# Graph attention: b of chunks 1 to 3 from the evicted y on VectorE, instead of extra columns in the projection

**Profiler page.** The page is one execution under the profiler, slowest core; times in us unless marked ns, Lnnn a source line. Parts: engine busy times, 40 slices in busy tenths (PEclk is TensorE's granted clock), DMA queues, the critical chain, the costliest instruction groups (busy, mean ns, idle before and its releaser), DMA issues.

```text
span 668.8 us, 18809 instructions; the slowest of 8 cores (666.7 to 668.8 us)
## 1 busy us (share of the span) xinstructions
PE 658.9 (99%) x7729; PEld 571.2 (85%) x7729; DVE 542.6 (81%) x1081; ACT 521.0 (78%) x912; POOL 76.0 (11%) x46
## 2 busy tenths in 40 slices
PE   7999999999999999999999999999999999999998
PEld 5666666666999999999999999999999999688864
DVE  7897799989897798798568999863899784779936
ACT  5664668887798989898659998881999788689715
POOL 0135545474000000000000000000000000000000
PEclk9999999999999999999999999999999999999999
DMA  8999998962454342433334546372666695000403
GB/s 248 324 313 329 298 282 258 333 222 102 127 159 112 95 113 79 128 88 113 103 117 122 144 131 159 110 214 59 172 180 201 198 204 192 25 3 2 127 1 125
DMA packets 30364, 105.58 MB, mean 158 GB/s; under 512 B 3382, under 2 KB 3894, under 8 KB 30152
## 3 DMA queue, kind: packets, MB, share of 16 engines
q1 hardware_dynamic: 30280, 104.39, 52.4%
HBM read 85.47 MB, written 18.91 MB: 156 GB/s over the span
## 4 chain that ended last, share of the span: by engine, by line
PE 88%; DMA 4%; DVE 4%; ACT 3%; issue 1%; SPq 0%; DVEq 0%; ACTq 0%
PE acc L717 31%; PE yb L636 15%; PE yb L638 15%; PE yb L637 15%; DMA hT<-hT_by_tile 3%; PE xT L631 2%; PE acc L631 2%; ACT m L851 2%; PE acc L700 1%; PE acc L702 1%; PE acc L701 1%; PE yb L700 1%; DMA seq_y<-x 1%; PE yb L702 1%; PE yb L701 1%
## 5 line engine op out<-in xcount | busy, mean ns | idle before, releaser
L851 ACT ACTIVATE m<-arow,bs 128x512 int8<-128x512 f32 x480 | 306.1, 710 | 30.1 <-PE acc L717 22.3
L717 PE MATMUL acc<-vals,m 128*128 128x130 f16 x3968 | 242.4, 220 | 0.2 <-DVE acc_sb L1179 0.2
L717 PEld LDWEIGHTS acc<-vals,m 128*128 128x128 fp8e4 x3968 | 234.7, 98 | 2.1 <-issue 0.5
L636 PE MATMUL yb<-wy,hT 128*128 128x260 f16 (+1 forms) x512 | 133.6, 261 | 1.6 <-DMA hT<-hT_by_tile 1.5
L637 PE MATMUL yb<-wy,hT 128*128 128x260 f16 (+1 forms) x512 | 133.5, 261 | 0.0
L638 PE MATMUL yb<-wy,hT 128*128 128x260 f16 (+1 forms) x512 | 133.5, 261 | 0.0
L636 PE MATMUL yb<-wx,hT 128*128 128x195 f16 (+1 forms) x416 | 115.6, 278 | 0.8 <-DVE wx L1033 0.6
L638 PE MATMUL yb<-wx,hT 128*128 128x195 f16 (+1 forms) x416 | 115.5, 278 | 0.0
L637 PE MATMUL yb<-wx,hT 128*128 128x195 f16 (+1 forms) x416 | 115.5, 278 | 0.0
L1163 DVE SCALAR_TENSOR_TENSOR vals<-vals,prod 128x520 f16<-128x520 f16 x128 | 83.5, 694 | 18.3 <-ACT vals L870 18.3
L870 ACT ACTIVATE vals<-prod 128x520 f16<-128x520 f32 x128 | 74.6, 633 | 7.5 <-DVE prod L1155 7.4
(11 more groups left out here) (193 smaller groups left out, 902.0 us busy)
## 6 DMA issues: line engine op xcount, KB each, us to landing
hT<-hT_by_tile SPq DMA_DIRECT2D x87, 512.0 KB, 4.5
seq_y<-x SPq DMA_DIRECT2D x31, 512.0 KB, 10.4
hT_by_tile<-hT SPq DMA_DIRECT2D x20, 512.0 KB, 7.9
m<-adj SPq DMA_DIRECT2D x12, 512.0 KB, 10.3
arow<-a_by_head SPq DMA_DIRECT2D x16, 256.0 KB, 6.5
wst<-w_out SPq DMA_DIRECT2D x8, 512.0 KB, 5.7
hT_by_tile<-prod SPq DMA_DIRECT2D x6, 512.0 KB, 9.5
hT_by_tile<-hid SPq DMA_DIRECT2D x6, 512.0 KB, 7.6
```

What stands on the lines that cost most here:

```text
L636: pe.matmul(y, left[:, 0, k, :], hi[:, k, c0:c1], start=k == 0, stop=False)
L717: i = pe.matmul(acc[:, it, m * 2 * DC:(m + 1) * 2 * DC], mask[:, j, it * P:(it + 1) * P], vals[:, u % V_SLOTS, j, m, 0:2 * DC], start=b == ...
L851: i = act.activation(m1s[m1_slot(u)][:, j, :].bitcast(I8), arow[:, h % AROW_SLOTS, :], ACT.Sign, bias=bs[:, h, b * BLK + j:b * BLK + j + 1])
```

**Old kernel.**

- time, median of 3 runs: 672.03 us (671.7 to 672.43)
- the profiled execution: 670.61 us, span of its slowest core 668.8 us
- spans of the 8 cores: 666.7 to 668.8 us
- TensorE busy: 658.9 us (99%), 7729 matmuls
- weight loads (overlap the matmuls): 571.2 us (85%)
- VectorE busy: 542.6 us (81%), 1081 instructions
- ScalarE busy: 521.0 us (78%), 912 instructions
- GpSimd busy: 76.0 us (11%)
- chain that ended last: TensorE 88%, DMA 4%, VectorE 4%, ScalarE 3%

**Task.**

```python
N, D_IN, H = 4096, 1024, 16; DH = 64
h = jnp.maximum(_layernorm(x, axis=-1), 0.0)
seq = (h @ W_seq).reshape(N, H, DH)
score1 = jnp.einsum('nhd,d->hn', seq, a1)
score2 = jnp.einsum('nhd,d->hn', seq, a2)      # this is "b"
scores = score1[:, :, None] + score2[:, None, :]
scores = jax.nn.leaky_relu(scores, negative_slope=0.2)
scores = scores + (1.0 - adj)[None, :, :] * MASK_VAL
attn = jax.nn.softmax(scores, axis=-1)
hidden = jnp.einsum('hij,jhd->ihd', attn, seq).reshape(N, D_IN)
out = x + jax.nn.elu(hidden @ W_out + b_out)
```

**Patch.** The projections of chunks 1 to 3 have 256 and 192 columns instead of 260 and 195. VectorE makes b of a tile out of the evicted y in SBUF: a product with a2 into a spare stretch, then a sum over 64. For tile q this stands one item later, behind the values of item q + 1; the last tile of a chunk is done in its own item. The products and sums of a2 times W, their split in halves on ScalarE and VectorE and the semaphores of both are gone; the staged weights are free one step earlier. A projection waits for the eviction of y alone. Comparisons that stood in the item in which their b was made come one item later.

```diff
--- before.py
+++ after.py
@@ -47,7 +47,6 @@
 H0 = tuple(sum(CH[:c]) for c in range(NP))
 CHUNK = tuple(c for c in range(NP) for _ in range(CH[c]))
 BCOL = tuple(n * DH for n in CH)
-COLS = (BCOL[0],) + tuple(n * DC for n in CH[1:])
 Q = NP * T
 
 
@@ -192,7 +191,7 @@
             for n, js in PARTS_COMPARED[u]:
                 compared[n] += [(u, j) for j in js]
         else:
-            n = LATE_COMPARED[u] if u in LATE_COMPARED else max(at[u - COMPARE_LEAD], known + 2 * (known == join))
+            n = LATE_COMPARED[u] if u in LATE_COMPARED else max(at[u - COMPARE_LEAD], known + 1 + (known == join))
             compared[n] += [(u, j) for j in range(BLK)]
         masked[at[u - LEAD] if u >= LEAD else T - LEAD + u].append(u)
         i = u - NB * H0[c]
@@ -219,7 +218,6 @@
 W_AT |= {T + 10 + 2 * k: (2, k) for k in range(K)}
 W_AT |= {2 * T + (7 if k == 1 else 4 + 2 * k): (3, k) for k in range(K)}
 W_AT |= {3 * T + n: (4, k) for k, n in enumerate((6, 8, 11, 14, 19, 22, 26, 29))}
-WA_AT = {n + 3: c for n, (c, k) in W_AT.items() if k == K - 1 and c < NP}
 
 WO_HEADS = (CH[0] - 1, H0[2], H0[2] + 1, H0[2] + 2)
 TURNED_SLOT, MORE_SLOT = 3, 4
@@ -300,7 +298,7 @@
         def sem(name):
             return ctx.enter_context(nc.semaphore(name))
 
-        wx = sb("wx", [P, 2, K, COLS[0]], F16)
+        wx = sb("wx", [P, 2, K, BCOL[0]], F16)
         wy = sb("wy", [P, 2, K, WROW], F16)
         wst = sb("wst", [P, 2 * D])
         seq_x = sb("seq_x", [P, CH[0], T, DC])
@@ -327,7 +325,6 @@
         top_all = sb("top_all", [P, H])
         ident = sb("ident", [P, P])
         a12 = sb("a12", [P, 2, DH])
-        wa = sb("wa", [P, K, CH[1]])
         a_prod = sb("a_prod", [P, CH[0], DH])
         ones_row = sb("ones_row", [BIAS_ROWS, P], F16)
         stats = sb("stats", [P, 2, 6])
@@ -351,6 +348,7 @@
 
         adj_stage = [m0[:, s].rearrange("p j i -> p (j i)").bitcast(F32) for s in range(M0_SLOTS)]
         adj_stage.append(hidT_first[:].rearrange("p k x i -> p (k x i)").bitcast(F32)[:, 0:ADJ_CHUNK * OWN])
+        b_part = (wst[:, K * BCOL[2]:K * BCOL[2] + BCOL[1]], a_prod[:].rearrange("p h d -> p (h d)")[:, BCOL[2]:2 * BCOL[2]])
         b_prod = ex[:].rearrange("p m h t -> p (m h t)")[:, 0:2 * BCOL[0]].rearrange("p (h t d) -> p h t d", h=CH[0], t=2)
         lo_f = lo_part[:].rearrange("p a b m d -> p (a b m d)")
         a_rows, ones_f = lo_f[0:1, 0:2 * DH], lo_f[0:1, 2 * DH:2 * DH + P]
@@ -400,7 +398,7 @@
         def weights(c):
 
             w = (wx, wy)[c % 2]
-            return w[:, 0, :, 0:COLS[c]], w[:, 1, :, 0:COLS[c]]
+            return w[:, 0, :, 0:BCOL[c]], w[:, 1, :, 0:BCOL[c]]
 
         def hidT_ps(n, p):
             if n < K - 1:
@@ -419,8 +417,6 @@
         w_later, a_loaded = sem("w_later"), sem("a_loaded")
         ones_f_made, a_spread, a12_made = sem("ones_f_made"), sem("a_spread"), sem("a12_made")
         whi_made, wlo_made = sem("whi_made"), sem("wlo_made")
-        wa_prod_made, wa_made = sem("wa_prod_made"), sem("wa_made")
-        wa_hi_made, wa_lo_made = sem("wa_hi_made"), sem("wa_lo_made")
         wo_loaded = [sem(f"wo_loaded{s}") for s in range(2)]
         adj_loaded = [sem(f"adj_loaded{s}") for s in range(ADJ_SLOTS)]
         adj_made = sem("adj_made")
@@ -435,7 +431,8 @@
         hT_stored = [sem(f"hT_stored{s}") for s in range(HT_SLOTS_0)]
         hT_loaded = [sem(f"hT_loaded{s}") for s in range(HT_SLOTS)]
         y_done, y0_taken, y_taken = sem("y_done"), sem("y0_taken"), sem("y_taken")
-        b_prod_made, b0_taken, b_taken = sem("b_prod_made"), sem("b0_taken"), sem("b_taken")
+        b_prod_made, b0_taken = sem("b_prod_made"), sem("b0_taken")
+        b_part_made, b_taken = sem("b_part_made"), sem("b_taken")
         a_prod_made, a_made = sem("a_prod_made"), sem("a_made")
         aT_done, aT_taken, arow_stored = sem("aT_done"), sem("aT_taken"), sem("arow_stored")
         arow_loaded = [sem(f"arow_loaded{s}") for s in range(AROW_SLOTS)]
@@ -461,6 +458,10 @@
         def unit_done(u):
             return 2 * u + 2
 
+        def part_of(c):
+
+            return b_part[c > 1][:, 0:BCOL[c]].rearrange("p (h d) -> p h d", d=DH)
+
         def products_of(c):
 
             return 2 * NB * (H0[c] + CH[c])
@@ -512,14 +513,11 @@
                 def load_w_later(c):
 
                     if c > 1:
-                        sp.wait_ge(wa_made, K * (c - 1))
+                        sp.wait_ge(wlo_made, K * c)
                     sp.dma_start(wst[:, 0:K * BCOL[c]], w_seq[c]).then_inc(w_later, 16)
 
                 def load_w_out(k):
-                    if k < 2:
-                        sp.wait_ge(wa_made, K * (NP - 1))
-                    else:
-                        sp.wait_ge(wlo_made, K * NP + k - 1)
+                    sp.wait_ge(wlo_made, K * NP + max(k - 1, 0))
                     sp.dma_start(wo_in[:, k % 2], w_out[k * P:(k + 1) * P, :]).then_inc(wo_loaded[k % 2], 16)
 
                 def load_own(t):
@@ -646,11 +644,9 @@
                     if c:
                         if q % T == 0:
                             pe.wait_ge(wlo_made, K * (c + 1))
-                            pe.wait_ge(wa_lo_made, c)
 
                     if q >= T + 2:
                         pe.wait_ge(y_taken, q - T - 1)
-                        pe.wait_ge(b_taken, q - T - 1)
                     elif q >= 2:
                         pe.wait_ge(y0_taken, q - 1)
                     for k in range(K):
@@ -661,7 +657,7 @@
                             pe.wait_ge(wlo_made, k + 1)
                             if k == K // 2:
                                 pe.wait_ge(lo_made, 2)
-                        i = multiply(yb[:, q % 2, 0:COLS[c]], hTs[slot(v)], k, weights(c), 0, COLS[c])
+                        i = multiply(yb[:, q % 2, 0:BCOL[c]], hTs[slot(v)], k, weights(c), 0, BCOL[c])
                     i.then_inc(y_done, 1)
 
                 def turn_a(c):
@@ -761,7 +757,6 @@
 
                         if u == UNITS - 2 * NB - 1:
                             pe.wait_ge(y_taken, Q - T)
-                            pe.wait_ge(b_taken, Q - T)
                         if u in OUT_BEHIND:
                             for k in OUT_BEHIND[u]:
                                 project_out(0, k)
@@ -831,11 +826,6 @@
                         act.wait_ge(prod_made, 2 * NB * (WO_HEADS[k // 2] + 1))
                         to, of = wo[k][:, 0, :], wo_in[:, k % 2]
                     act.activation(to, of, ACT.Copy, scale=W_SCALE).then_inc(whi_made, 1)
-
-                def take_wa_hi(c):
-                    act.wait_ge(wa_made, K * c)
-                    act.activation(weights(c)[0][:, :, BCOL[c]:COLS[c]], wa[:, :, 0:CH[c]], ACT.Copy, scale=W_SCALE
-                                   ).then_inc(wa_hi_made, 1)
 
                 def compare(u, j):
                     h, b = divmod(u, NB)
@@ -943,8 +933,6 @@
                     c, k = W_AT.get(n, (0, 0))
                     if c:
                         split_hi(c, k)
-                    if n in WA_AT:
-                        take_wa_hi(WA_AT[n])
                     if n == 3 * T + 6:
                         act.wait_ge(bias_loaded, 32)
                         act.activation(bias_parts, bias, ACT.Copy, scale=W_SCALE).then_inc(bias_hi_made, 1)
@@ -1032,29 +1020,17 @@
                         to, of, hi = wo[k][:, 1, :], wo_in[:, k % 2], wo[k][:, 0, :]
                     dve.scalar_tensor_tensor(to, of, W_SCALE, hi, ALU.mult, ALU.subtract).then_inc(wlo_made, 1)
 
-                def sum_wa(c, k):
-                    n = K * (c - 1) + k
-
-                    dve.wait_ge(wlo_made, K * c + k + 1)
-                    rows = wst[:, k * BCOL[c]:(k + 1) * BCOL[c]].rearrange("p (h d) -> p h d", d=DH)
-                    dve.tensor_tensor(rows, rows, a12[:, 1:2, :].to_broadcast([P, CH[c], DH]), ALU.mult
-                                      ).then_inc(wa_prod_made, 1)
-                    if k == 0 and c > 1:
-
-                        dve.wait_ge(wa_lo_made, c - 1)
-                    dve.wait_ge(wa_prod_made, n + 1)
-                    dve.tensor_reduce(wa[:, k, 0:CH[c]], rows, AX_X, ALU.add).then_inc(wa_made, 1)
-
-                def take_wa_lo(c):
-                    hi, lo = (w[:, :, BCOL[c]:COLS[c]] for w in weights(c))
-                    dve.wait_ge(wa_hi_made, c)
-                    dve.scalar_tensor_tensor(lo, wa[:, :, 0:CH[c]], W_SCALE, hi, ALU.mult, ALU.subtract).then_inc(wa_lo_made, 1)
-
                 def take_b(q):
+
                     c, t = q // T, tile_at(q)
-                    dve.wait_ge(y_done, q + 1)
-                    dve.tensor_scalar(bs[:, H0[c]:H0[c] + CH[c], t], yb[:, q % 2, BCOL[c]:COLS[c]], Y_UNSCALE, None, ALU.mult
-                                      ).then_inc(b_taken, 1)
+                    if q == T:
+                        dve.wait_ge(wlo_made, 2 * K)
+                    dve.wait_ge(y_taken, q - T + 1)
+                    dve.wait_ge(b_taken, q - T)
```

(13 more changed lines are left out.)

**Estimate beforehand.** The prediction took TensorE, never resting from 160 us on, as the bound, with VectorE still fitting. Its sum was 672.0 - 3.3 (narrower projections) + 2.1 (late VectorE) = 670.8 us, range 668.4 to 676.0.

**Effect.** Slower: a run takes 1.4% more time than it did.

The changed kernel takes 681.99 us (median of 4 runs) against 672.08 us before: ratio 1.0141, 95% interval 1.0125 to 1.0157, 1.4% slower. Spans of the 8 cores are 675.6 to 680.2 us (before 666.7 to 668.8).

The account below looks back on a forecast made before the run.

Parts of the forecast that it names:

- What TensorE saves: Projections of chunks 1 to 3: narrower matmuls save 1.3 us in chunk 1, 2.0 us in chunks 2 and 3, 3.3 us at most.
- What VectorE gains: Product and sum replace b's copy: +22 us in chunk 1, +18 us each in chunks 2, 3; 6 us each gone in 1, 2.
- the overlap: VectorE at 96% in chunk 1, 93% in chunk 2 still fits, mostly filling its own waits; 2.1 us given back.
- a few late items: Start of chunk 1: VectorE late with values or evicted y a few times, giving back about two thirds of a gain.
- keep the gain better: Chunks 2 and 3 were to keep their gain from the narrower projection, 2.0 us, better than chunk 1.
- The rival named in the forecast: Chunk 1 bound by VectorE, its waits not shrinking: 6 to 7 us longer, kernel 675 us; slower by over 0.2% given 0.37.

**Why the prediction was wrong.**

The forecast was 670.8 us (668.4 to 676.0), slightly faster; the kernel took 682.0 us, 1.4% slower.

**The main cause.** An item is one tile's projection and one unit of attention, 64 matmuls of one head. Product and sum of b make VectorE's item at the start of a chunk 6.34 us long where it was 5.55 us, while TensorE's item is 6.25 us. VectorE starts each chunk behind and used to catch up by 0.7 us an item; now it can't, and TensorE waits for its sums and evictions. With one column copied in place of product and sum, everything else as in the change, the kernel took 667.95 us (ratio 0.9962 to the kernel before, which took 670.36 us beside it); with product and sum in the first ten tiles of each chunk alone it took 679.41 us (1.0136), and in the other 22 alone 670.95 us (1.0002).

**What TensorE saves was about right.** 3.3 us were forecast as the most, from steps of 0.111 us between matmuls of 260 columns. The steps became 0.109 us, and with b copied the kernel won 0.38%, 2.5 us.

**What VectorE gains was right.** 0.42 + 0.42 us a tile were forecast and measured. Over the three chunks the forecast's terms add up to 46 us more of busy time (22 + 18 + 18 - 6 - 6); between the maxima of chunks 0 and 3 VectorE's busy time rose by 44 us (from 330 to 374 us). In the window of 160 to 325 us 159 us busy were forecast and 153.0 us seen, in 325 to 440 us 107 us and 102.9 us, as the late kernel did less of the chunk in the same window.

**The step that failed** was the overlap: "The sums say that it still fits, and most of what it gains fills waits of its own", with 2.1 us put down for the rest. In place of 2.1 us, 1.79% or 12 us were lost against the kernel with b copied. The balance was struck over a whole chunk, where VectorE was 87% busy. It had to be struck over the first ten items. In the 40 us from 170 us on VectorE was already busy 37.0 us before the change. Six tiles with 0.7 us more each moved its first sum of a head from 200.03 to 204.40 us; 1.5 us of that was room, and TensorE waited the other 2.9 us. The forecast did name the start of chunk 1 as the place without idle time; it took the loss there for a few late items, worth 2.1 us.

**Chunks 2 and 3 do not keep the gain better,** though the forecast said so. They lost 2.5 and 7.3 us on the slowest core, 2.5 and 4.9 us on a core with its clock untouched, against 3.3 and 3.5 us in chunk 1. They open in the same way, and the division of a head pair, 2.7 us of VectorE, falls into the crowded items. A smaller mean load (93% forecast for chunk 2, 96% for chunk 1) said nothing of it. With product and sum in chunk 3 alone that chunk took 116.8 to 118.4 us, with b copied 111.0 to 112.4 us. How much of chunk 3's loss goes through its waits for loads of hT (3.9 us on the slowest core, 0.4 to 2.9 us on the others) is open.

**The rival named in the forecast had the right side and the wrong place.** It gave 675 us from chunk 1 alone, bound by VectorE all through, as VectorE's waits would not shrink. In fact they did: between the maxima of chunks 0 and 3 its waits for y from TensorE went from 43.8 to 21.3 us. Nearly all of that lay in the later parts of the chunks, where there was room; in the 40 us or so at their starts there had been under 5 us in all, and none was left.

**What the loss is not.** The comparisons of ScalarE one item later, put alone into the kernel before, cost 0.16% (671.69 us). And it is no steady price per microsecond added: with the sum but no product, a third of the added time, the kernel took 671.41 us (0.9989), 0.27% over b copied; with both it was 1.79%. The bend is soft: by the three cores whose clock held throughout it is a quarter of the loss for that third of the time (2.7 of 11.3 us).

**The clock took a part that no row of before shows.** Behind waits of 2.1 to 3.1 us TensorE ran at half of its clock for a while on five of the eight cores. Its granted clock on core 0 was 1.00 until the wait that ends at 204.68 us, 0.50 from 206 to 208 us and 1.00 again from 209 us. The unit of attention behind that wait, which takes 3.79 us on cores 2 and 5, on core 0:

```profile
204.68 5.42 PE L713 MATMUL acc<-vals,m 128*128 128x130 f16 x64 [3.05 <-DVE acc_sb L1155]
```

That is 1.6 us more. Chunk 1 took 175.6 to 175.8 us on the four cores whose clock held there and 177.0 to 177.4 us on the four others. Those four whose clock held had waited just as long, 2.9 to 3.1 us, so such a wait can bring the half clock and need not. By the Trainium skill, "TensorE: Matmul & The Clock Gate", Part 1, the clock gate has two states, 1.2 GHz when TensorE has been idle and 2.4 GHz when it has been busy; this trace agrees as to the two levels, 0.50 and 1.00, and the half stands behind waits. So a wait that VectorE causes can cost more than its length. Most of the loss is without it: the three cores whose clock was 1.00 throughout ended 8.9 to 9.2 us later than before, the slowest core of all 11.4 us later.

**What to carry to other kernels.**

Before work is put on an engine that runs in order, compare the length of its item with that of the engine it feeds, in the items where most of its work comes together, and not the busy shares of a stage. Where the fed engine is only a few tenths of a microsecond slower, those tenths are what lets the feeder catch up after a point at which it had to wait for everything (here the maximum over all tiles); work that uses them up costs far more than its share. The first ten of 32 tiles cost 1.74% for product and sum, the other 22 only 0.40%. But these 0.40% were as much as the narrower projection had won (ratio 1.0002 to the kernel before), so even that was no gain. Whether the change pays when the first ten tiles' work is put behind the crowded items, or on an engine that is idle there, no run tried.

**What the runs showed of the hardware.**

A product of VectorE can be four times as long beside GpSimd. The products of a2 with W for chunk 1, which the change removes, ran in chunk 0 of the kernel before; their group up to 160 us:

```profile
L1040 DVE TENSOR_TENSOR wst<-wst,a 128x256 f32<-128x256 f32 x8 | 14.3, 1790 | 0.3
```

They took 1.79 us each on the mean, while the product of b with the same 256 elements takes 0.42 us in chunk 1. One of them in the timeline before, and GpSimd's beside it:

```profile
87.58 1.92 DVE L1040 TENSOR_TENSOR wst<-wst,a 128x256 f32<-128x256 f32 x1
```

```profile
87.37 1.86 POOL L603 TENSOR_TENSOR ex<-seq_x,a 128x768 f32<-128x768 f32 x1 [5.27 <-DVE bs L1076]
```

GpSimd's product ends at 89.23 us and VectorE's at 89.50 us. By the Trainium skill, "SBUF — State Buffer", section "SBUF: two separate sides", a VectorE operation with two SBUF inputs and a GpSimd operation that reads SBUF take one shared pair of ports in turns, each for a whole instruction; the trace agrees roughly, VectorE's product ending 0.27 us behind GpSimd's. The change freed 14.3 us of VectorE there, and chunk 0 ended no sooner (maximum of b at 167.7 to 169.3 us on the eight cores, before at 167.8 to 168.4 us): its path did not hang on them.
